# Eight graph and expert layers on one core: gated tiles with weights fetched per tile as stationary operand, and more tile work planned beside the side chains

## The chip, the core and the metric

The kernel runs on one core of a Trainium2 chip. The metric is device time in microseconds (us) for one launch. The core has five engines that work side by side and meet only through semaphores: PE (TensorE, matrix products), DVE (VectorE), ACT (ScalarE), POOL (GpSimd, here the sender of indirect DMAs) and SP (SyncE, here the issuer of most other DMAs). Each works through its own list of instructions in order.

## The reference

Eight layers, A to H, act in turn on `x` (8192 tokens of 128 numbers, float32). The change concerns layers F and H, and what lies between them, G:

```python
# F: top 2 of 8 experts, hidden size 341
h = _silu(flat @ w1[e].T) * (flat @ w3[e].T);  y = h @ w2[e].T
out = sum over the token's two experts of gate * y
# G: a graph convolution per graph of 64 nodes, normalised by degree
out = relu(A_norm @ (H @ W.T + b))
# H: layer norm, top 2 of 8 experts, hidden size 256
h = gelu(xn @ W1[e] + b1[e]);  y = sum over two experts of w * (h @ W2[e] + b2[e])
```

Each layer's input is normalised over the 128 numbers, and its output is added to `x`.

## The kernel before

**Tiles.** A layer with experts is worked in tiles of 128 rows that all belong to one expert. The 64 groups of 128 tokens are split into two halves of 32. For each half the route is computed (which expert, which row, which weight), then POOL sends every token group twice into a row buffer in memory, sorted by expert: 64 indirect DMAs per half (`Dispatch.send`, L1853). SP loads the rows back by pairs of tiles (`ExpertRun.load`, L1920), the engines work on the tile, and POOL sends its 128 results to the place of each token (L2255 in layer F, L2396 in layer H). There are 72 tiles per half in each layer, 144 results in all. `Combine` then loads a group's two results (L2432), adds them to `x` on DVE (L2446, L2454) and takes the statistics for the next norm.

**A gated tile (layer F, `GatedRun`).** PE turns the rows (transpose, L2153); ACT copies them to `xT` (L2205). PE multiplies `xT` as stationary operand with the 341 columns of the expert's up weights (L2160) and of its gate weights (L2168); all experts' weights lie in on-chip memory. ACT takes Silu of the first (L2211), DVE multiplies by the second (L2240). PE transposes the product in three pieces (L2179), ACT copies it out (L2217), PE does the down product in three pieces (L2188), and ACT scales by the token's weight (L2225). Up, gate, transposed tile and down product have one bank of the accumulator each.

**A pair of Gelu tiles (layer H, `GeluRun`).** SP copies each tile's up weights within on-chip memory (L2294), PE turns and multiplies (L2312, L2324), ACT applies Gelu (L2357), PE does the down products (L2334), and DVE both adds the bias (L2375) and scales by the weights (L2382).

**The order.** For layers E to H one planner writes each engine's list on the host: `plan_of_last_layers` (L2934) gives every step an engine, a length, the steps it waits for and a rank, and `Plan.solve` places the steps in time. Only the resulting order goes into the kernel. `Pace` holds the times at which tiles are due. Per half h, `side` plans the *side chain*: combine of F's half, norm, layer G, norm, layer H's logits and route, after which layer H's rows of that half can be sent. `beside` says how many tiles are spread over the 100 units of time of that chain: 16 gated tiles beside the first (L2989), 18 pairs of Gelu tiles beside the second. The tiles left over are due while POOL sends layer H's rows.

## Time and profile before

| | |
|---|---|
| median of 3 runs | 2014.6 us (2014.49 to 2016.9) |
| the profiled execution's own time | 2010.53 us |
| its span, first to last instruction | 2008.8 us |
| busy over the span: PE, DVE, ACT, POOL | 78%, 59%, 46%, 50% |
| mean granted clock of TensorE | 0.869 of full speed |
| moved by DMA | 239.23 MB, 119 GB/s over the span |

A busy share is what the hardware recorded as an engine's own work; for POOL the issue of the next indirect DMA between two recorded ones is not counted. Layers E to H take the span from about 984 us on.

### The profile page before, as it was taken

Reading aid. Unit: us, or ns where it says so; the run is one execution under the profiler, and the core shown is the slowest. Engines: PE = TensorE matmul, PEld = TensorE weight load, DVE = VectorE, ACT = ScalarE, POOL = GpSimd, SP = SyncE. Lnnn points to the kernel's source line nnn. Section 1 sums busy time; section 2 is a strip of 40 time slices with the busy share of each in tenths; the row PEclk is TensorE's granted clock in tenths of the full one; section 3 lists DMA queues with packets and bytes.
Section 4 is the critical chain, followed back from the end, with each engine's and each line's share of the span. In section 5 each row is a group of like instructions: output and inputs, shape, how many; then the busy total and the mean of one; then the engine's idle time right before and its main releaser. Section 6 shows DMA issues by size and latency. Waiting matters only on the chain. (4 is left out here: it accounts for less than half of the span.)

```text
span 2008.8 us, 39977 instructions
## 1 busy us (share of the span) xinstructions
PE 1564.5 (78%) x10918; PEld 1302.6 (65%) x10918; DVE 1190.9 (59%) x3745; ACT 925.0 (46%) x2580; POOL 996.4 (50%) x999
## 2 busy tenths in 40 slices
PE   2999995599929897999675659996889857753782
PEld 1777764499828786999443537775767547743672
DVE  5899985488857865555687653326642147711454
ACT  1444443266525342444585626665756426410230
POOL 2999961766435400111001767772157732577763
PEclk9999995599969997999886669998999968865796
DMA  9970006277637502666420122223122252432775
GB/s 216 257 159 2 2 2 156 68 213 216 200 97 215 168 22 80 191 191 190 141 58 8 52 71 81 77 79 115 38 81 82 62 165 71 126 116 75 225 239 156
DMA packets 237684, 239.23 MB, mean 119 GB/s; under 512 B 51103, under 2 KB 192763, under 8 KB 236323
## 3 DMA queue, kind: packets, MB, share of 16 engines
q1 hardware_dynamic: 211795, 176.70, 33.0%
q0 software_dynamic: 25680, 59.97, 8.9%
q8 instruction: 103, 1.69, 0.4%
q14 instruction: 106, 0.87, 0.1%
HBM read 138.01 MB, written 82.82 MB: 110 GB/s over the span
## 5 line engine op out<-in xcount | busy, mean ns | idle before, releaser
L2255 POOL DMA_INDIRECT dram_F_result<-Z_y,Z_place x144 | 143.6, 997 | 137.3 <-ACT Z_y L2225 103.2
L2396 POOL DMA_INDIRECT dram_H_result<-Z_y,Z_place x144 | 144.7, 1005 | 129.3 <-DVE Z_y L2382 94.2
L1853 POOL DMA_INDIRECT dram_F_rows<-Z_XM,Z_F_rows x128 | 124.3, 971 | 158.3 <-DVE Z_F_rows L1693 119.1
L2240 DVE TENSOR_TENSOR Z_act_h<-Z_h,psum 128x341 f32<-128x341 f32 x144 | 73.6, 511 | 173.6 <-PE psum L2168 155.8
L830 POOL TENSOR_TENSOR all_X<-all_X,all_L_ffn_bo 128x128 f32<-128x128 f32 x64 | 29.1, 455 | 244.0 <-DVE D_lnb L120 244.0
L1853 POOL DMA_INDIRECT dram_H_rows<-Z_XM,Z_H_rows x128 | 122.8, 959 | 44.0 <-issue 39.0
L116 DVE BATCH_NORM_STATS2 all_STATS<-all_X 128x6 f32<-128x128 f32 x512 | 122.4, 284 | 36.6 <-DMA all_X<-in_x 7.8
L2334 PE MATMUL psum<-Hw_w_down,Z_hT 128*128 x576 | 95.2, 320 | 55.0 <-DVE Z_h L2375 52.9
L2188 PEld LDWEIGHTS psum<-Fw_w_down,Z_hT 128*128 128x128 f32 (+1 forms) x864 | 112.6, 197 | 32.7 <-issue 11.0
L2188 PE MATMUL psum<-Fw_w_down,Z_hT 128*128 (+1 forms) x864 | 126.0, 283 | 7.2 <-ACT Z_y L2225 4.4
L2334 PEld LDWEIGHTS psum<-Hw_w_down,Z_hT 128*128 128x128 f32 x576 | 85.3, 227 | 62.0 <-issue 60.6
L351 POOL TENSOR_TENSOR A_k_wide<-A_qk,A_head_of 128x1024 f32<-128x1024 f32 x64 | 121.5, 1898 | 7.8 <-ACT A_qk L309 2.8
L2168 PE MATMUL psum<-Fw_w_gate,Z_xT 128*128 x288 | 112.1, 472 | 7.3 <-DVE Z_act_h L2240 6.6
L2052 ACT ACTIVATE B_hT<-psum,B_wt 128x128 f32<-128x128 f32 x320 | 90.8, 371 | 57.1 <-PE psum L2028 35.7
L2375 DVE TENSOR_TENSOR Z_h<-psum,Hw_b_down 128x128 f32<-128x128 f32 x144 | 40.0, 290 | 129.9 <-DMA dram_H_result<-Z_y,Z_place 71.7
L2160 PE MATMUL psum<-Fw_w_up,Z_xT 128*128 x288 | 110.6, 466 | 2.5 <-ACT Z_xT L2205 1.8
L2111 POOL DMA_INDIRECT dram_B_result<-B_y,B_place x80 | 80.0, 1000 | 63.7 <-DVE B_y L2098 44.8
L2324 PE MATMUL psum<-Z_xT,Hw_b_up 128*128 128x128 f32 x576 | 91.4, 312 | 12.4 <-ACT Z_hT L2357 9.9
L2357 ACT ACTIVATE Z_hT<-psum 128x512 f32<-128x512 f32 x72 | 43.0, 598 | 121.6 <-PE psum L2334 102.8
L1853 POOL DMA_INDIRECT dram_B_rows<-B_XM,B_rows x64 | 62.4, 975 | 73.2 <-DVE B_rows L1811 52.3
L2324 PEld LDWEIGHTS psum<-Z_xT,Hw_b_up 128*128 128x128 f32 x576 | 84.0, 225 | 16.1 <-issue 15.9
L2019 PE MATMUL psum<-B_xT,B_wt 128*128 128x128 f32 x640 | 85.6, 280 | 3.4 <-ACT B_hT L2052 2.4
(416 smaller groups left out, 4472.1 us busy)
## 6 DMA issues: line engine op xcount, KB each, us to landing
D_wt<-dram_D_weights SPq DMA_DIRECT2D x64, 514.0 KB, 3.5
B_wt<-in_L_ffn_tile SPq DMA_DIRECT2D x80, 258.0 KB
Hw_b_up<-Hw_w_up SPq DMA_DIRECT2D x144, 128.0 KB
dram_F_rows<-all_blank SPq DMA_DIRECT2D x1, 9504.0 KB, 66.8
dram_H_rows<-all_blank SPq DMA_DIRECT2D x1, 9504.0 KB, 82.1
Z_xt<-dram_F_rows SPq DMA_DIRECT2D x72, 132.0 KB, 2.3
Z_xt<-dram_H_rows SPq DMA_DIRECT2D x72, 132.0 KB
D_w<-in_L_ffn_Wr POOLq DMA_DIRECT2D x8, 1024.0 KB, 5.4
```

Of the source, the lines that this page charges most:

```text
L116: return dve.bn_stats(STATS[:, bass.ds(t, 1), :].rearrange("p o s -> p (o s)"), tile_of(X, t))
L351: nc.gpsimd.tensor_tensor(k_wide[w % 2][:, :, :], bcast(qk[w][:, 1:2, :], [P, HEADS, P]), bcast(head_of[:, :].unsqueeze(2), [P, HEADS, P]) ...
L1853: pool.indirect_dma_start(self.rows.rearrange("n c -> (n c)").unsqueeze(1), bass.IndirectOffsetOnAxis(ap=self.ROWS[:, t, k:k + 1], axis=0) ...
L2019: last = nc.tensor.matmul(self.pUp[t % 2][:, c * P:(c + 1) * P], self.wt[t % self.W_SLOTS][:, f0:f0 + nf], self.xT[t % 2], start=True, sto ...
L2052: last = nc.scalar.activation(self.hT[t % 2][:, c, :], self.pUp[t % 2][:, c * P:(c + 1) * P], ACT.Relu, bias=self.wt[t % self.W_SLOTS][:, ...
L2160: nc.tensor.matmul(self.pUp[:, 0:m.hidden], self.xT[t % 2], self.w_up[:, bass.ds(e, 1), :].rearrange("p o f -> p (o f)"), start=True, stop ...
L2168: nc.tensor.matmul(self.pGate[:, 0:m.hidden], self.xT[t % 2], self.w_gate[:, bass.ds(e, 1), :].rearrange("p o f -> p (o f)"), start=True, ...
L2188: last = nc.tensor.matmul(self.pY[:, 0:D], self.hT[t % 2][0:nf, c, :], self.w_down[0:nf, bass.ds(e, 1), c, :].rearrange("p o d -> p (o d)" ...
L2255: pool.indirect_dma_start(self.result, bass.IndirectOffsetOnAxis(ap=self.place[v][:, t % 2:t % 2 + 1], axis=0), self.y[u][:, t % 2, :], No ...
L2324: last = nc.tensor.matmul(self.pUp[p % 2][:, at:at + P], self.wt[p % self.W_SLOTS][:, i, f0:f0 + nf], self.xT[p % 2][:, i, :], start=True, ...
L2334: last = nc.tensor.matmul(self.pY[p % 2][:, i * D:(i + 1) * D], self.hT[p % 2][:, i, c, :], self.w_down[:, bass.ds(e, 1), c, :].rearrange( ...
L2396: pool.indirect_dma_start(self.result, bass.IndirectOffsetOnAxis(ap=self.place[v][:, i:i + 1], axis=0), self.y[u][:, i, :], None, bounds_c ...
```

## The change

1. **Gated tiles.** The up and gate weights no longer stay on chip. Host code stacks them as `L2_ffn_tile`, and SP fetches one tile's 128 x 2 x 341 numbers (349 KB) from memory into one of four slots (`wt_F`). A fetch waits until the gate product four tiles earlier is done. The fetched weights are now the stationary operand and `xT` the moving one, in three pieces of 128, 128 and 85 hidden rows. The products so come out with the hidden numbers on the partitions, as the down product needs them: the three transposes and ACT's copy go, DVE writes `hT` itself, and the bank that is set free holds every second down product.
2. **Gelu pairs.** ACT does the two scalings by weight (`weigh`), DVE keeps the bias add.
3. **The plan.** 28 gated tiles instead of 16 are due beside the first side chain; all 36 pairs of H's first half are due by the end of the second; H's first-half combine is due earlier, every 8 units instead of 6. The planner's lengths and waits follow.
4. Unused output code is removed.

```diff
-    per_tile = m.act == "relu"
+    per_tile = m.act != "gelu"
-    w_gate = sc.sb("w_gate", [P, E, H]) if m.gated else None
...
 class GatedRun(ExpertRun):
+        def load_weights(t):
+            e = experts.of(t, 0)
+            if t == 0:
+                self.room_free(sp)
+            if t >= self.W_SLOTS:
+                sp.wait_ge(self.gate_done, t - self.W_SLOTS + 1)
+            sp.dma_start(self.wt[t % self.W_SLOTS][:, :, :],
+                         self.weights_of[bass.ds(e, 1), :, :, :].rearrange("o p a f -> (o p) a f")
+                         ).then_inc(self.w_in[t % self.W_SLOTS], 16)
...
+        def product(t, a, bank):
+            for c, (f0, nf) in enumerate(m.chunks):
+                last = nc.tensor.matmul(bank[0:nf, c * P:(c + 1) * P], self.wt[t % self.W_SLOTS][:, a, f0:f0 + nf],
+                                        self.xT[t % 2], start=True, stop=True)
+            return last
...
-            nc.tensor.matmul(self.pUp[:, 0:m.hidden], self.xT[t % 2],
-                             self.w_up[:, bass.ds(e, 1), :].rearrange("p o f -> p (o f)"),
-                             start=True, stop=True)._wait_ge(self.xT_ready, t + 1).then_inc(self.up_done, 1)
+            product(t, 0, self.pUp).then_inc(self.up_done, 1)
...
-        def turn_h(t):
-            pe.wait_ge(self.act_ready, t + 1)
...
-            if t >= 1:
-                pe.wait_ge(self.y_ready, t)
+            if t >= 2:
+                pe.wait_ge(self.y_ready, t - 1)
...
-            dve.tensor_tensor(self.act_h[t % 2], self.h[t % 2], self.pGate[:, 0:m.hidden],
-                              ALU.mult).then_inc(self.act_ready, 1)
+            dve.tensor_tensor(self.hT[t % 2], self.h[t % 2].rearrange("p (c q) -> p c q", c=n),
+                              self.pGate[:, 0:n * P].rearrange("p (c q) -> p c q", c=n), ALU.mult).then_inc(self.hT_ready, 1)
...
 class GeluRun(ExpertRun):
+        def weigh(p):
+            u = p % self.SLOTS
+            self.slot_free(act, p)
+            act.wait_ge(self.down_read, p + 1)
+            for i in range(2):
+                last = nc.scalar.activation(self.y[u][:, i, :], self.yc[p % 2][:, i, :], ACT.Copy,
+                                            scale=self.weight[u][:, i:i + 1])
+            last.then_inc(self.y_ready, 1)
...
-            dve.wait_ge(self.down_read, p + 1)
-            for i in range(2):
-                last = dve.tensor_scalar(self.y[u][:, i, :], self.yc[p % 2][:, i, :], self.weight[u][:, i:i + 1], None,
-                                         ALU.mult)
-            last.then_inc(self.y_ready, 1)
...
 def plan_of_last_layers():
-    beside = 16
+    beside = 28
...
-    beside = 18
-    gelu.run(3, start, start + 8)
-    gelu.run(beside, start + 8, start + 8 + chain)
     routed = start + 8 + chain
-    left = half_tiles(0) // 2 - 3 - beside
-    end = routed + 2.56 * (half[1] + left)
-    gelu.run(left, routed, end)
+    end = routed + 2.56 * half[1]
+    gelu.run(half_tiles(0) // 2, start, routed)
...
-    plan_combine(plan, "H", 0, lambda g: end + 14 + 6.0 * g)
+    plan_combine(plan, "H", 0, lambda g: routed + 10 + 8.0 * g)
```

The order that follows, at three places. In it, `dram_F_rows` and `dram_H_rows` are a layer's sorted rows, `dram_F_result` and `dram_H_result` its results, `Z_part` a group's results on their way back, `Z_xt` a pair's rows, and `Z_wt_F` a gated tile's weights; xN is the number of like instructions in a row.

POOL, from layer F's last row sends to layer H's first, before:

```order
L1853 DMA dram_F_rows<-Z_XM,Z_F_rows 2433024x1 x2
L2255 DMA dram_F_result<-Z_y,Z_place 16384x128 x29
L1853 DMA dram_H_rows<-Z_XM,Z_H_rows 2433024x1 x4
L2255 DMA dram_F_result<-Z_y,Z_place 16384x128
L1853 DMA dram_H_rows<-Z_XM,Z_H_rows 2433024x1 x2
```

and now:

```order
L1850 DMA dram_F_rows<-Z_XM,Z_F_rows 2433024x1 x2
L2256 DMA dram_F_result<-Z_y,Z_place 16384x128 x40
L1850 DMA dram_H_rows<-Z_XM,Z_H_rows 2433024x1 x4
L2256 DMA dram_F_result<-Z_y,Z_place 16384x128
L1850 DMA dram_H_rows<-Z_XM,Z_H_rows 2433024x1 x2
```

Eleven more results of layer F stand between the two (40 for 29), and one more ahead of them: 102 results ahead of layer H's first rows, where 90 stood.

POOL, from layer F's last results to the end, before:

```order
L1853 DMA dram_H_rows<-Z_XM,Z_H_rows 2433024x1 x2
L2255 DMA dram_F_result<-Z_y,Z_place 16384x128 x9
L2396 DMA dram_H_result<-Z_y,Z_place 16384x128 x34
L1853 DMA dram_H_rows<-Z_XM,Z_H_rows 2433024x1 x8
L2396 DMA dram_H_result<-Z_y,Z_place 16384x128 x2
L1853 DMA dram_H_rows<-Z_XM,Z_H_rows 2433024x1 x4
...
L1853 DMA dram_H_rows<-Z_XM,Z_H_rows 2433024x1 x4
L2396 DMA dram_H_result<-Z_y,Z_place 16384x128 x84
```

and now:

```order
L2256 DMA dram_F_result<-Z_y,Z_place 16384x128
L1850 DMA dram_H_rows<-Z_XM,Z_H_rows 2433024x1 x2
L2256 DMA dram_F_result<-Z_y,Z_place 16384x128 x7
L2401 DMA dram_H_result<-Z_y,Z_place 16384x128 x62
L1850 DMA dram_H_rows<-Z_XM,Z_H_rows 2433024x1 x64
L2401 DMA dram_H_result<-Z_y,Z_place 16384x128 x82
```

Twenty-eight results of layer H moved ahead of the 64 row sends of its second half, and none is left between these.

SP, where the combine of layer F's first half is loaded, before:

```order
L1920 DMA Z_xt<-dram_F_rows 128x2x132 x42
L2432 DMA Z_part<-dram_F_result 128x512 x6
L1920 DMA Z_xt<-dram_F_rows 128x2x132
L2432 DMA Z_part<-dram_F_result 128x512 x2
L1920 DMA Z_xt<-dram_F_rows 128x2x132
L2432 DMA Z_part<-dram_F_result 128x512 x8
L1920 DMA Z_xt<-dram_F_rows 128x2x132
```

and now:

```order
L2437 DMA Z_part<-dram_F_result 128x512 x6
L1868 TENSOR_LOAD Z_F_tile_e
L1868 ISA x2
L2149 REGISTER_ALU
L2149 ISA
L2149 DMA Z_wt_F<-in_L_ffn_tile 128x682
...
L2149 DMA Z_wt_F<-in_L_ffn_tile 128x682
L2437 DMA Z_part<-dram_F_result 128x512 x2
```

Weight fetches, each with a wait for a gate product, now stand between the loads of the combine.

## Rows read from the trace of the kernel before

**Rows 1.** Busy time by stretch: length, engines (instructions), granted clock, DMA share, GB/s.
```profile
core 0: us, PE busy (x) PEld busy (x) DVE busy (x) ACT busy (x) POOL busy (x), PEclk, DMA share, GB/s
410.00:500.00 90.00, 87.59 (x756) 84.97 (x755) 74.99 (x249) 58.43 (x223) 63.32 (x64) 1.00 0.79 219
1196.40:1344.90 148.50, 148.28 (x887) 113.38 (x886) 48.03 (x141) 94.58 (x250) 112.59 (x115) 1.00 0.27 78
1368.70:1468.70 100.00, 73.15 (x480) 59.59 (x478) 76.37 (x270) 66.03 (x158) 17.32 (x17) 0.93 0.26 76
1468.70:1622.90 154.20, 141.73 (x772) 107.10 (x773) 34.31 (x106) 81.52 (x217) 115.14 (x118) 0.91 0.27 78
1622.90:1747.10 124.20, 85.32 (x616) 79.07 (x614) 87.11 (x346) 62.02 (x135) 34.67 (x34) 0.86 0.40 127
1747.10:1861.60 114.50, 58.05 (x266) 50.68 (x266) 22.99 (x106) 13.75 (x28) 87.28 (x90) 0.56 0.31 96
1861.60:1981.10 119.50, 86.55 (x648) 80.80 (x648) 58.31 (x240) 34.02 (x72) 84.15 (x84) 0.87 0.68 206
```

**Rows 2.** POOL's timeline: start, us, line, operation, operands, idle time before and releaser.
```profile
1365.37 0.98 POOL L2255 DMA_INDIRECT dram_F_result<-Z_y,Z_place  x1 [0.30 <-issue]
...
1627.18 0.98 POOL L2396 DMA_INDIRECT dram_H_result<-Z_y,Z_place  x1 [4.29 <-DVE Z_y L2382]
...
1747.15 0.96 POOL L1853 DMA_INDIRECT dram_H_rows<-Z_XM,Z_H_rows  x1 [3.60 <-issue]
1748.41 0.96 POOL L1853 DMA_INDIRECT dram_H_rows<-Z_XM,Z_H_rows  x1 [0.30 <-issue]
...
1978.79 0.98 POOL L2396 DMA_INDIRECT dram_H_result<-Z_y,Z_place  x1 [0.31 <-issue]
1980.08 0.98 POOL L2396 DMA_INDIRECT dram_H_result<-Z_y,Z_place  x1 [0.30 <-issue]
```

**Rows 3.** PE's timeline over one gated tile of layer F.
```profile
1353.90 0.49 PE L2179 MATMUL psum<-all_ident,Z_act_h 128*128 128x128 f32 x3
1354.23 0.74 PE L2160 MATMUL psum<-Fw_w_up,Z_xT 128*128 x2
1354.80 0.74 PE L2168 MATMUL psum<-Fw_w_gate,Z_xT 128*128 x2
...
1356.16 0.49 PE L2179 MATMUL psum<-all_ident,Z_act_h 128*128 128x128 f32 x3
```

**Rows 4.** PE's timeline in layer B, weights fetched from memory per tile.
```profile
431.34 1.06 PE L2019 MATMUL psum<-B_xT,B_wt 128*128 128x128 f32 x8
432.23 1.06 PE L2028 MATMUL psum<-Bw_w_down,B_hT 128*128 x8
```

**Rows 5.** Groups, first side stretch: line, operation, shapes, count, busy us, mean ns.
```profile
L2240 DVE TENSOR_TENSOR Z_act_h<-Z_h,psum 128x341 f32<-128x341 f32 x14 | 7.1, 506 | 3.1 <-PE psum L2168 2.6 <-ACT Z_h L2211 0.5
...
L2217 ACT ACTIVATE Z_hT<-psum 128x384 f32<-128x384 f32 x15 | 7.3, 487 | 1.2 <-PE psum L2179 1.1
...
L2225 ACT ACTIVATE Z_y<-psum,Z_weight 128x128 f32<-128x128 f32 x16 | 5.9, 369 | 4.9 <-PE psum L2188 4.8
```

**Rows 6.** Groups of DVE and ACT, second side stretch.
```profile
L2375 DVE TENSOR_TENSOR Z_h<-psum,Hw_b_down 128x128 f32<-128x128 f32 x34 | 9.0, 286 | 3.5 <-PE psum L2334 1.6 <-issue 1.2 <-DVE Z_place L1940 0.3
...
L2382 DVE TENSOR_SCALAR Z_y<-Z_h,Z_weight 128x128 f32<-128x128 f32 x34 | 8.5, 292 | 0.6
...
L2357 ACT ACTIVATE Z_hT<-psum 128x512 f32<-128x512 f32 x20 | 12.0, 598 | 9.1 <-PE psum L2324 7.3 <-PE psum L2334 1.7
...
L2350 ACT ACTIVATE Z_xT<-psum 128x256 f32<-128x256 f32 x20 | 7.6, 381 | 16.2 <-PE psum L2312 16.2
```

**Rows 7.** Waits, us in total, times, longest: layer B; then first side stretch.
```profile
PE psum L2019 <- DMA B_wt<-in_L_ffn_tile: 1.0, 1, 1.0
...
SPq L1912 <- PE psum L2153: 40.0, 6, 12.3
...
DVE all_adj L2643 <- DMA all_adj<-in_adjT: 4.6, 5, 1.4
```

More of the change, by code:

```diff
@@ L1018, in expert_weights @@
         loads.append((w_up[:, e, :], g_in[m.src + "_up"][e].rearrange("e d f -> d e f")))
-        if m.gated:
-            loads.append((w_gate[:, e, :], g_in[m.src + "_up3"][e].rearrange("e d f -> d e f")))
     for c, (f0, nf) in enumerate(m.chunks):
@@ L1030, in expert_weights @@
     loads = [(dst, src, loaded) for dst, src in loads]
-    return (w_up, w_gate, w_down, b_up, b_down), loaded, loads
+    return (w_up, w_down, b_up, b_down), loaded, loads
 SENDS = 8
@@ L1480, in __init__ @@
         self.nc, self.m, self.logits, self.bank = nc, m, logits, bank
-        self.w_up, self.first_row = weights[0], weights[3]
+        self.w_up, self.first_row = weights[0], weights[2]
         self.loaded, self.n_loads = loaded, n_loads
@@ L1887, in __init__ @@
         self.h = [sc.sb(f"h{u}", [P, self.HALF_ROW]) for u in range(2)]
-        self.act_h = [sc.sb(f"act_h{u}", [P, self.HALF_ROW]) for u in range(2)]
         self.hT = [sc.sb(f"hT{u}", [P, 4, P]) for u in range(2)]
@@ L2135, in sp @@
     def sp(self, sp):
+        experts = TileExperts(sp, self.m, self.TILE_E, self.route.routed)
         def load(t):
@@ L2177, in turn_h, with gate @@
+        def gate(t):
+            if t >= 1:
                 pe.wait_ge(self.hT_ready, t)
-            for c, (f0, nf) in enumerate(m.chunks):
-                last = nc.tensor.transpose(self.pH[0:nf, c * P:(c + 1) * P], self.act_h[t % 2][:, f0:f0 + nf],
-                                           self.ident[:, :])
-            last.then_inc(self.h_turned, 1)
+            product(t, 1, self.pGate).then_inc(self.gate_done, 1)
         def down(t):
             e = experts.of(t, 1)
-            if t >= 1:
-                pe.wait_ge(self.y_ready, t)
+            if t >= 2:
+                pe.wait_ge(self.y_ready, t - 1)
@@ L2193, in down @@
             last.then_inc(self.down_done, 1)
-        return phases(None, turn, None, up, None, gate, None, turn_h, None, down)
+        return phases(None, turn, None, up, None, gate, None, None, None, down)
     def act(self, act):
@@ L2224, in finish @@
             act.wait_ge(self.down_done, t + 1)
-            nc.scalar.activation(self.y[u][:, t % 2, :], self.pY[:, 0:D], ACT.Copy,
+            nc.scalar.activation(self.y[u][:, t % 2, :], self.pY[t % 2][:, 0:D], ACT.Copy,
                                  scale=self.weight[u][:, t % 2:t % 2 + 1]).then_inc(self.y_ready, 1)
-        return phases(None, None, turn, None, silu, None, None, None, turn_h, None, finish)
+        return phases(None, None, turn, None, silu, None, None, None, None, None, finish)
     def dve(self, dve):
@@ L2234, in activate @@
             if t == 0:
-                dve.memset(self.pH[P // 2:P, 2 * P:3 * P], 0.0).then_inc(self.cleared, 1)
+                for bank in (self.pUp, self.pGate):
+                    dve.memset(bank[P // 2:P, 2 * P:3 * P], 0.0).then_inc(self.cleared, 1)
             dve.wait_ge(self.gate_done, t + 1)
@@ L2809, in plan_gated @@
         early = lambda p, pairs, odd=1: ("xF", p, 2 * (pair - pairs) + odd)
+        half = int(t >= first_tile(1))
         if t % 2 == 0:
@@ L2849, in plan_gelu @@
         plan.add(k(7), "PE", 0.92, [k(6), k(8, 2)], rank=r[7])
-        plan.add(k(10), "DVE", 0.34, [k(0), k(9, 2 * slots), k(8, slots)] + ([("xF", 11, last)] if p == 0 else []), rank=r[10])
-        plan.add(k(8), "DVE", 1.25, [k(7), k(10), k(9, slots)], rank=r[8])
-        plan.add(k(9), "POOL", 2.56, [k(8)], seen=4.7, rank=r[9])
+        plan.add(k(10), "DVE", 0.34, [k(0), k(9, 2 * slots), k(12, slots)] + ([("xF", 11, last)] if p == 0 else []), rank=r[10])
+        plan.add(k(8), "DVE", 0.62, [k(7), k(12, 2)], rank=r[8])
+        plan.add(k(12), "ACT", 0.78, [k(8), k(10), k(9, slots)], rank=r[12])
+        plan.add(k(9), "POOL", 2.56, [k(12)], seen=4.7, rank=r[9])
 def plan_combine(plan, m, h, due):
@@ L3192, in last_layers @@
         ring = ExpertRing(sc)
+        wt_F = [sc.sb(f"wt_F{u}", [P, 2, EXPERTS["F"].hidden]) for u in range(GatedRun.W_SLOTS)]
         part = [sc.sb(f"part{u}", [P, 2, GT, D]) for u in range(Combine.PARTS)]
@@ L3343, in program @@
                 layer_norm(nc, "lnE", STATS, MEAN, R, SHIFT=SHIFT)
-        if STAGES[-1] not in EXPERTS:
-            with nc.Block() as block:
-                @block.sync
-                def _(sp):
-                    sp.dma_start(out.rearrange("(t p) d -> p t d", p=P), X[:, :, :]).then_inc(x_out, 16)
-                    sp.wait_ge(x_out, 16)
 def kernel(**inputs):
```

82 lines of the change are left out of this document (37 added, 45 removed).

## The prediction

> **What bounds the kernel now.** I read the table by stretches first, because the share of busy time over the whole span hides that layers F and H alternate between two kinds of stretch [rows 1]. From 1196 to 1345 us, 1469 to 1623 and 1747 to 1981 POOL sends rows or results without a pause: the timeline shows one row send every 1.26 us (1747.15, 1748.41) and one result every 1.29 (1978.79, 1980.08), of which only 0.96 to 0.98 is the busy share [rows 2]. From 1469 to 1623 us it sent 118 in 154.2 us, 1.307 each. In those stretches POOL sets the end, and PE, ACT and DVE only have to keep up.
>
> Between them lie the two side stretches, 1345 to 1469 and 1623 to 1747 us, in which one half's results are combined, normalised, convolved and routed. POOL sends 29 and 34 results there and is otherwise idle, since no rows exist before the route is done. DVE carries the chain: 76.4 of 100 us from 1368.7, against 73.2 of PE and 66.0 of ACT; in the second, 87.1 of 124.2 against 85.3 and 62.0 [rows 1]. So a result sent during a side stretch is free, and each one sent later costs 1.29 us.
>
> **What the change does to POOL.** The order is fixed on the host, so it can be counted. Ahead of layer H's first rows stand 102 results of F (62 and 40) where 90 stood (61 and 29): 12 results leave the stretch from 1469 us. At its 1.307 us that is **-15.7**. Ahead of H's second rows stand 62 results where 34 stood. From there to the last result POOL has 64 rows and 82 results instead of 64 and 110: 64 x 1.26 + 82 x 1.29 = 186 us of sends instead of 223. Before, the stretch took 234 us (1747.1 to 1981.1): 11 us were stalls, all in the last piece (84 results, 108.4 us of sends in 119.5). After the change the second half of H no longer overlaps the sends of rows, except for the last 5 pairs (10 results, 12.9 us). These cover the way of the first new pair: rows landing, load, turn, product, Gelu, product, two more steps, where POOL sat idle 4.3 us before layer H's very first result (1627.18) with rows landed and loaded long before [rows 2]; with landing, load and an idle PE I take about 12. PE is nearly idle for 80 us by then. It was granted 0.56 of full speed in that stretch before, and I expect the lower level, 1.2 GHz, for the first pairs. H's first-half combine also moves together with the start of the second half. I take stalls of 16 instead of 11, with ends 8 and 24, so 202 instead of 234: **-32**.
>
> **What it does to a gated tile.** Before, one tile holds PE for 2.26 us (1353.90 to 1356.16): three transposes 0.33, up 0.57, and 1.36 for gate, turn and down [rows 3]. Up and gate now load the weights as stationary operand, three products each of 128 moving columns. The nearest rows are layer B's, made in this form with weights from memory: four such products in 0.89 us (431.34 to 432.23), 0.22 each, so 0.67 [rows 4]. The tile becomes 2.26 - 0.33 + 2 x 0.10 = 2.13: the transposes go, and up and gate cost 0.1 more each. ACT loses the 0.49 us eviction of the transposed tile, and DVE's product grows from 341 to 384 columns, 0.51 to 0.57 [rows 5]. The Trainium skill, "TensorE: Matmul & The Clock Gate", section "LDWEIGHTS (loading the stationary operand)", speaks against this swap: a load costs P/1.2 ns for P columns of stationary operand, however little is then streamed through it. An estimate from that figure is 107 ns for each of the four further loads of a tile, 0.43 us if none is hidden, and a tile of 2.26 - 0.33 + 0.43 = 2.36; the whole sum would be about 7 us worse. Rows 4 show the loads hidden behind the products.
>
> Each tile also fetches 349 KB. Before, POOL sent 61 results (by the order) in the 148.5 us from 1196.4, a tile per 2.43 us. At that pace the weights are 144 GB/s on the 78 of before, 222 in all; layer B ran at 219 GB/s, and in 90 us PE waited 1.0 us for its weights [rows 1, 7]. I cost the fetch at nothing in the POOL stretches, with the four slots (some 9 us of lead) as cover, and 5 us at most in the first 20 us of the first side stretch, where the combine's loads come on top.
>
> **First side stretch.** From the last row send at 1344.9 to the last first-half result at 1365.37 us took 20.5 us, at PE's pace after the first four [rows 2]. A tile 0.13 us shorter, and the lead that a PE with 2.13 us a tile gains on POOL's 2.43 in the stretch before (it had none: 148.3 of 148.5 us busy), save some 5 us (ends 0 and 8). Against that, twelve more tiles lie beside the chain. DVE: 12 x 0.57 + 18 x 0.06 = 7.9 us on 76.4. PE: 12 x 2.13 - 18 x 0.13 = 23.2 on 73.2, so 96 of 100 us [rows 1]. ACT loses 18 evictions of 0.49, 9 us, which pays for most of the twelve added tiles [rows 5]. The chain grows by between 0 (all in idle time) and 23 (none); I take 9, just above DVE's own growth, since DVE is the engine of the chain. Together **+4**, ends -8 and +20.
>
> **Second side stretch.** H's finish is split: DVE keeps the bias add (0.57 a pair), and the two scalings go to ACT. On DVE 14 more finishes cost 14 x 0.57 = 8.0, and 17 pairs of scalings fall away, 17 x 0.58 = 9.9: nothing [rows 6]. ACT gains 14 turns and Gelus (0.98) and 31 pairs of scalings; the nearest row, F's scaling out of the accumulator, gives 0.37 each [rows 5, 6]: 13.7 + 22.9 = 37 us on 62.0, 99 of 124. PE gains some 15 pairs of eight products of 0.22 and two turns, about 30 on 85.3. ACT and PE become the fullest engines, and a step of the chain must now queue behind tile work on both. Lower end 0 (DVE's balance), upper end 20 (PE's 115 us at 80% busy). I take **+8**, nearer DVE's row, as it still holds most steps of the chain.
>
> **Sum.** -15.7 - 32 + 4 + 8 = -35.7 us on the span of 2008.8. The profiled run took 2010.5 us, 4.1 less than the median of 2014.6, a difference I carry over unchanged: 2014.6 - 35.7 = 1979.
>
> **Rivals.**
> 1. *The side chains pay much of it back.* With PE at 96 of 100 us and ACT at 99 of 124, the chains take +14 and +17 instead of +4 and +8: -15.7 - 32 + 31 = -17, **1998**. For it: the fills just worked out. Against: no stretch before combines such fills with a chain, and tile work is planned into gaps.
> 2. *The chains hardly notice.* They take -3 and +1, and the last piece's stalls stay at 11: -15.7 - 37 - 2 = -54, **1960**. For it: DVE's unchanged load in the second stretch, and a PE kept at 2.4 GHz (0.93 and 0.86 granted before).
> 3. *SP's queue, slower than before.* Each weight fetch waits on SP for the gate product three tiles back, and the combine's and adjacency's loads stand behind it in the same queue. Sixteen loads in the first side stretch held back one tile interval each (100 us / 30 tiles = 3.3) cost 53 us: +17, **2032**. It decides from 36 / 16 = 2.2 us a load. For it: SP already waited 40.0 us there for turns [rows 7]. Against: in spite of those waits DVE lost only 4.6 us to adjacency loads [rows 7].
> 4. *The weights come late, no change.* The Trainium skill's page "Trainium Kernel Development and Optimization", section "Key Constraints", says that DMAs of all queues interleave on the same 16 engines. As a mechanism here: with 0.25 us lost on each of 144 tiles the gain is gone, **2015**. Layer B's 219 GB/s speaks against it.
>
> **How the numbers follow.** Forecast 0.60, rival 1 0.18, rival 2 0.11, rival 3 0.06, rival 4 0.05. The forecast's own ends are near -50 and -20. The range reaches down into rival 2 and up past rival 1: 1962 to 2000, leaving out rivals 3 and 4 and half of rival 2. About 0.2%, 4 us, is what a measurement of this kernel can tell from no change: rivals 3 and part of 1 and 4 lie outside or at it, so faster 0.88, same 0.05, slower 0.07.
>
> **What would show it.** POOL's results before H's first and second row sends (102, 62), sent at the old pitch; tile pitch 2.1 us in the stretch after the last F rows; side stretches of about 128 and 132 us instead of 124 and 124; from H's second row send to the last result 202 us. It is wrong if PE waits for the weights' slots, if SP's loads for combine or adjacency reach DVE late, or if the POOL idle after the second row sends is far over 5 us.

## The result, and the profile after

The changed kernel takes 1991.0 us (median of 4 runs, 1982.89 to 1996.36) against 2015.75 beside it: a ratio of 0.9873, 95% interval 0.9838 to 0.9908. Its profiled run took 1990.01 us, with a span of 1988.2 against 2008.8, 20.6 less. The prediction was 1979, range 1962 to 2000: faster as forecast, and inside the range, but with 25 us gained instead of 36.

Busy time by stretch after the change, columns as in [rows 1]; the stretches are cut at POOL's sends:

```profile
core 0: us, PE busy (x) PEld busy (x) DVE busy (x) ACT busy (x) POOL busy (x), PEclk, DMA share, GB/s
...
1196.40:1344.10 147.70, 145.64 (x1266) 140.18 (x1266) 52.16 (x146) 67.47 (x198) 110.68 (x114) 1.00 0.81 236
1356.90:1480.20 123.30, 103.26 (x837) 98.29 (x836) 87.88 (x306) 74.17 (x187) 32.07 (x32) 0.93 0.55 165
1480.20:1614.50 134.30, 101.43 (x787) 93.56 (x788) 26.92 (x78) 45.96 (x126) 102.27 (x106) 0.92 0.59 174
1614.50:1757.60 143.10, 112.99 (x876) 106.68 (x876) 91.68 (x379) 92.42 (x227) 63.13 (x64) 0.90 0.49 152
```

POOL's timeline of the same run, as in [rows 2]: the last first-half result of F, H's first row send, F's last result, the first row send of H's second half, the first result of that half, the longest stall, the last result.

```profile
1356.94 0.98 POOL L2256 DMA_INDIRECT dram_F_result<-Z_y,Z_place  x1 [0.30 <-issue]
...
1480.18 0.96 POOL L1850 DMA_INDIRECT dram_H_rows<-Z_XM,Z_H_rows  x1 [0.30 <-issue]
...
1614.48 0.98 POOL L2256 DMA_INDIRECT dram_F_result<-Z_y,Z_place  x1 [0.30 <-issue]
...
1757.56 0.96 POOL L1850 DMA_INDIRECT dram_H_rows<-Z_XM,Z_H_rows  x1 [0.30 <-issue]
...
1851.92 0.98 POOL L2401 DMA_INDIRECT dram_H_result<-Z_y,Z_place  x1 [0.99 <-ACT Z_y L2366]
...
1870.71 0.98 POOL L2401 DMA_INDIRECT dram_H_result<-Z_y,Z_place  x1 [5.86 <-ACT Z_y L2366]
...
1959.32 0.98 POOL L2401 DMA_INDIRECT dram_H_result<-Z_y,Z_place  x1 [0.30 <-issue]
```

Ahead of the longest stall PE waited for rows:

```profile
1868.24 0.69 PE L2313 MATMUL psum<-all_ident,Z_xt 128*128 128x128 f32 x2 [5.38 <-DMA Z_xt<-dram_H_rows]
```

Such sends cut layers F to H of any of these kernels into five stages: the *lead* (last row send of F to its last first-half result), *S1* (from there to H's first row send), *R1* (to F's last result), *S2* (to the first row send of H's second half) and *R2* (to the last result). All stages in us, from POOL's timelines; "first add" is the time from the start of S1 to the first addition of the combine on DVE, "ahead" the number of F's results ahead of H's first-half rows and of H's results ahead of its second-half rows:

| run | lead | S1 | first add | ahead | R1 | S2 | R2 | ratio to before |
|---|---|---|---|---|---|---|---|---|
| before | 21.4 | 103.4 | 5.5 | 90, 34 | 153.2 | 125.2 | 232.9 | 1 |
| changed | 12.9 | 123.2 | 12.6 | 102, 62 | 134.3 | 143.1 | 201.8 | 0.9873 [0.9838, 0.9908] |
| e1_gated16 | 12.9 | 114.2 | 11.3 | 90, 62 | 152.0 | 144.4 | 202.1 | 0.9941 [0.9920, 0.9962] |
| e2_gelu_left | 12.9 | 122.1 | 10.4 | 102, 36 | 134.2 | 126.0 | 235.5 | 0.9961 [0.9946, 0.9976] |
| e3_weigh_dve | 12.9 | 120.7 | 10.4 | 102, 62 | 134.3 | 154.8 | 200.2 | 0.9929 [0.9900, 0.9959] |
| e4_slots8 | 12.9 | 122.8 | 13.0 | 102, 62 | 134.3 | 140.4 | 201.7 | 0.9854 [0.9825, 0.9882] |
| e5_thin | 12.9 | 118.6 | 6.7 | 102, 62 | 134.3 | 143.4 | 201.8 | 0.9861 [0.9831, 0.9892] |
| e6_route_first | 12.9 | 116.5 | 10.4 | 98, 52 | 143.6 | 139.0 | 216.8 | 0.9930 [0.9908, 0.9952] |
| e7_gated36 | 12.9 | 127.4 | 9.5 | 109, 62 | 125.2 | 146.8 | 202.0 | 0.9885 [0.9845, 0.9925] |
| e8_free_sp | 12.9 | 118.2 | 8.1 | 102, 62 | 134.3 | 142.1 | 202.9 | 0.9863 [0.9815, 0.9910] |
| e9_combine_first | 12.9 | 120.7 | 6.9 | 102, 62 | 134.3 | 144.6 | 203.5 | 0.9885 [0.9856, 0.9913] |
| e10_gated48 | 12.9 | 141.6 | 12.4 | 118, 62 | 113.8 | 142.4 | 202.5 | 0.9842 [0.9802, 0.9883] |
| e11_old_tile | 21.4 | 120.7 | 5.5 | 101, 62 | 135.8 | 146.7 | 203.8 | 0.9900 [0.9864, 0.9937] |
| e12_both | 12.9 | 127.8 | 6.7 | 112, 62 | 121.2 | 140.3 | 201.7 | 0.9827 [0.9806, 0.9849] |

Stages that an edit does not touch show how far one profile can be trusted: with the same tiles, R1 agrees within 0.1 us and R2 within 2.1; S1 lies between 120.7 and 123.2 in four kernels with 28 tiles and the fetches in front, S2 between 140.3 and 146.8 in ten with 31 pairs and the scalings on ACT. The first addition itself lies between 9.5 and 13.0 in the kernels with the fetches in front. A few us in one profile's S1 or S2 are no finding.

Of the changed kernel's 20.6 us, POOL's stages gave 18.9 (R1) and 31.1 (R2), the lead 8.5; S1 took back 19.8 and S2 17.9.

**Where S1's 19.8 us lie.** The four windows run from the last first-half result to the first output of the convolution added to `x`, to the last such output, to the route, and to the first row send. Before:

```profile
1365.40:1399.00 33.60, 19.71 (x111) 15.74 (x109) 24.25 (x82) 17.11 (x42) 7.36 (x7) 0.80 0.51 157
1399.00:1435.10 36.10, 30.45 (x226) 26.33 (x225) 29.57 (x108) 29.91 (x76) 3.93 (x4) 1.00 0.14 35
1435.10:1454.50 19.40, 18.10 (x124) 14.61 (x124) 9.98 (x41) 14.63 (x34) 4.20 (x5) 1.00 0.15 41
1454.50:1468.70 14.20, 8.19 (x44) 5.56 (x42) 13.31 (x46) 6.71 (x14) 3.76 (x4) 0.98 0.14 37
```

After:

```profile
1356.90:1400.20 43.30, 31.15 (x225) 29.48 (x225) 27.38 (x91) 19.04 (x48) 9.98 (x10) 0.80 0.66 214
1400.20:1438.60 38.40, 35.13 (x301) 33.46 (x300) 32.05 (x114) 30.62 (x81) 8.62 (x8) 1.00 0.43 121
1438.60:1460.40 21.80, 20.09 (x180) 19.73 (x180) 11.25 (x45) 14.41 (x35) 5.96 (x6) 1.00 0.50 141
1460.40:1480.20 19.80, 16.89 (x138) 15.63 (x136) 17.19 (x59) 10.10 (x25) 7.51 (x8) 1.00 0.61 168
```

The combine grew by 9.7 us, the convolution by 2.3, the logits by 2.4, the route by 5.6. In the convolution PE went from 84% to 91% busy; in the logits it was as full before (93%) as after (92%) and had 2.0 us more to do. In the route DVE's work grew by 3.9 us. The chain of work that ended last, at the head of S1 (start, us, what), shows both the new tile and what the combine waits for:

```profile
1358.59 1.33 PE psum L2171 x12
1359.92 0.67 PE psum L2194 x6
1360.59 0.11 PE psum L2166
1360.70 1.34 PE psum L2171 x12
1362.38 0.34 SPq L2149
1362.83 0.38 SPq L1916
1363.27 0.34 issue
1363.70 0.33 SPq L2437
1364.08 5.44 DMA Z_part<-dram_F_result
1369.54 0.70 DVE Z_part L2451
```

A gated tile is 1.33 + 0.67 + 0.11 = 2.11 us, against 2.26 in [rows 3]. SP issues a weight fetch (L2149) at 1362.38, as soon as the gate product (L2171) that it waited for is done, then a load of rows, and only then the combine's first load (L2437), which takes 5.44 us to land. The groups of DMA issues (count, size, median us from issue to landing) show the same for more of these loads; after, from 1355 to 1376 us, and before, from 1364 to 1376:

```profile
Z_part<-dram_F_result SPq DMA_DIRECT2D x12, 256.0 KB, 5.3
```

```profile
Z_part<-dram_F_result SPq DMA_DIRECT2D x10, 256.0 KB, 3.8
```

PE itself waited once for weights in S1, 4.7 us; whether that lengthened the chain is not shown.

```profile
1374.76 1.65 PE L2171 MATMUL psum<-Z_xT,Z_wt_F 128*128 128x128 f32 x6 [4.71 <-DMA Z_wt_F<-in_L_ffn_tile]
```

In the route, tile steps (L2241) now stand between the chain's own on DVE; the second row is one that also waits:

```profile
1463.23 0.55 DVE L2241 TENSOR_TENSOR Z_hT<-Z_h,psum 128x384 f32<-128x384 f32 x1
...
1471.71 0.55 DVE L2241 TENSOR_TENSOR Z_hT<-Z_h,psum 128x384 f32<-128x384 f32 x1 [0.41 <-ACT Z_h L2217]
1472.18 0.42 DVE L1674 TENSOR_TENSOR Z_z<-Z_cum,Z_steps 128x256 f32<-128x256 f32 x1
```

**S2's 17.9 us** split the same way, by DVE's timelines: 7.2 up to the first output of the convolution, 3.6 in the convolution, nothing in the logits (-0.5), 7.5 in the route, where DVE adds the bias of nine pairs between the steps. The route before:

```profile
1730.10:1747.15 17.05, 11.37 (x92) 10.47 (x91) 14.82 (x51) 6.78 (x12) 3.94 (x5) 1.00 0.46 148
```

and after:

```profile
1733.00:1757.60 24.60, 22.30 (x189) 21.38 (x188) 19.64 (x80) 16.98 (x41) 16.87 (x19) 1.00 0.54 167
```

DVE has 4.8 us more to do in it, and PE, with twice the instructions, is busy 91% of it.

### The profile page after: what moved, and what is told of

It is laid out like the page before. It is cut to its first block, busy times and chain, and to the rows that moved or that the text cites. A ratio compares the mean times of both kernels' runs of the same rounds, so it can differ in the third digit from the quotient of the medians.

```text
span 1988.2 us, 40979 instructions
## 1 busy us (share of the span) xinstructions
PE 1512.4 (76%) x11638; PEld 1331.7 (67%) x11638; DVE 1157.5 (58%) x3602; ACT 899.7 (45%) x2580; POOL 995.5 (50%) x999
## 4 chain that ended last, share of the span: by engine, by line
PE 20%; POOL 6%; DVE 6%; DMA 6%; issue 5%; SPq 4%; ACT 3%; DVEq 0%; POOLq 0%; ACTq 0%
PE psum L2171 6%; POOL dram_H_rows L1850 4%; PE psum L2194 3%; DMA Z_xt<-dram_H_rows 2%; PE psum L1441 2%; SPq L2295 2%; PE psum L2325 2%; POOL dram_F_result L2256 1%; PE psum L2335 1%; DMA Z_part<-dram_H_result 1%; PE psum L1433 1%; SPq L2437 1%; PE psum L1289 1%; DMA Z_part<-dram_F_result 1%; PE psum L2166 1%
## 5 line engine op out<-in xcount | busy, mean ns | idle before, releaser
L2171 PE MATMUL psum<-Z_xT,Z_wt_F 128*128 128x128 f32 (+1 forms) x1728 | 232.5, 283 | 23.5 <-DVE Z_hT L2241 12.3
L2171 PEld LDWEIGHTS psum<-Z_xT,Z_wt_F 128*128 128x128 f32 (+1 forms) x1728 | 206.6, 184 | 31.0 <-DVE Z_hT L2241 16.2
L2241 DVE TENSOR_TENSOR Z_hT<-Z_h,psum 128x384 f32<-128x384 f32 x144 | 79.7, 553 | 150.3 <-PE psum L2171 122.7
L2313 PE MATMUL psum<-all_ident,Z_xt 128*128 128x128 f32 x144 | 32.7, 313 | 131.9 <-DMA Z_xt<-dram_H_rows 129.3
L1935 DVE TENSOR_TENSOR Z_weight<-Z_xt 128x2 f32<-128x2 f32 x144 | 22.9, 160 | 164.0 <-DMA Z_xt<-dram_H_rows 91.4
L2313 PEld LDWEIGHTS psum<-all_ident,Z_xt 128*128 128x128 f32 x144 | 19.2, 160 | 136.7 <-DMA Z_xt<-dram_H_rows 119.8
L2217 ACT ACTIVATE Z_h<-psum 128x384 f32<-128x384 f32 x144 | 70.8, 492 | 81.9 <-PE psum L2171 53.6
L2224 ACT ACTIVATE Z_y<-psum,Z_weight 128x128 f32<-128x128 f32 x144 | 51.3, 367 | 106.5 <-PE psum L2194 77.4
L2366 ACT ACTIVATE Z_y<-Z_h,Z_weight 128x128 f32<-128x128 f32 x144 | 49.5, 395 | 95.5 <-DMA dram_H_result<-Z_y,Z_place 85.8
L2335 PE MATMUL psum<-Hw_w_down,Z_hT 128*128 x576 | 84.1, 294 | 8.5 <-DVE Z_h L2385 5.7
```

Source lines behind the costliest of these rows:

```text
L2171: last = nc.tensor.matmul(bank[0:nf, c * P:(c + 1) * P], self.wt[t % self.W_SLOTS][:, a, f0:f0 + nf], self.xT[t % 2], start=True, stop=True)
L2217: nc.scalar.activation(self.h[t % 2], self.pUp[:, 0:len(m.chunks) * P], ACT.Silu).then_inc(self.h_ready, 1)
L2241: dve.tensor_tensor(self.hT[t % 2], self.h[t % 2].rearrange("p (c q) -> p c q", c=n), self.pGate[:, 0:n * P].rearrange("p (c q) -> p c q", ...
L2335: last = nc.tensor.matmul(self.pY[p % 2][:, i * D:(i + 1) * D], self.hT[p % 2][:, i, c, :], self.w_down[:, bass.ds(e, 1), c, :].rearrange( ...
```

## The experiments

The theory, from these tables: POOL's terms hold, and the side chains lengthen because tile work lies beside them. The rival: the weight fetches delay the chain, by their bytes or by their place in SP's queue.

**e1: 16 gated tiles beside the first chain.**

```diff
-    beside = 28
+    beside = 16
```

> The changed kernel with 16 gated tiles due beside the first side chain, as before the change, instead of 28; all else as changed. In the changed kernel the stretch from the last first-half result to layer H's first row send was 123.2 us (103.4 before), the first added result came 12.6 us into it (5.4 before), and the route took 19.7 us (14.3 before). Theory, the tiles beside the chain are the price: the stretch falls by about 16, to 105 to 109 us, the route to 14 to 15.5; the 12 tiles come back behind the row sends (+15.7 there), and the total stays within 5 us of the changed kernel's 1991. Rival, the weight fetches are the price (they stand ahead of the combine's loads in the queue and on the same engines): the first added result still comes at 11 to 13 us, the stretch only falls to 113 to 117, and the total is 1995 to 2002.

S1 114.2, R1 152.0, total 2006.4 (ratio 0.9941). The twelve tiles cost S1 9.0 us, 0.75 each, and save POOL 17.7. S1 and the late first addition are in the rival's ranges, the route is back as the theory said, and the total is worse than either's. The same four windows:

```profile
1360.60:1401.50 40.90, 21.91 (x160) 20.13 (x158) 25.84 (x88) 14.78 (x36) 6.90 (x7) 0.75 0.59 188
1401.50:1436.20 34.70, 28.68 (x235) 26.59 (x236) 28.89 (x102) 28.18 (x73) 5.08 (x5) 1.00 0.34 90
1436.20:1460.60 24.40, 21.99 (x154) 21.36 (x153) 11.05 (x45) 13.64 (x29) 4.54 (x5) 0.79 0.33 89
1460.60:1474.80 14.20, 7.96 (x60) 6.91 (x58) 13.31 (x46) 5.76 (x12) 3.11 (x4) 0.95 0.39 105
```

With fewer tiles the route is back at 14.2 and the convolution below what it was before the change. The combine is still 7.3 us longer than before, and the logits took 24.4 us at a granted clock of 0.79, longer than with more tiles at 1.00 (154 instructions in 22.0 us of PE against 180 in 20.1). So 0.75 a tile is a price after a rebate: the extra tiles went with a higher clock.

**e4: eight slots for weights.**

```diff
-    W_SLOTS = 4
+    W_SLOTS = 8
+            if t >= 4:
+                sp.wait_ge(self.w_in[t % 4], 16 * (t // 4))
```

> The changed kernel with eight slots for gated weights instead of four, so that SP hardly ever waits for a gate product before a fetch; the order on every engine is unchanged. In the changed kernel SP waited 41.8 us for gate products between 1355 and 1481 us, and the combine's and adjacency's loads stood behind those waits. Theory, the tiles' work on PE, ACT and DVE is the price: the first added result comes earlier (6 to 8 us into the stretch instead of 12.6), but PE and DVE are as full as before, so that the stretch keeps 118 to 123 of its 123.2 us, and the total is 1986 to 1991. Rival, SP's waits are the price: the stretch falls to 110 or less, and the total to 1978 or less.

Nothing moved: first addition 13.0, S1 122.8, ratio 0.9854. But the edit did not do what its expectation says: the planner, told of eight slots, put the fetches earlier in SP's list, and SP waited as before (waits of SP's queue in S1: us in total, times, longest):

```profile
SPq L2151 <- PE psum L2173: 33.3, 23, 4.0
```

It says nothing on SP's waits; e8 was made for that.

**e5: fewer bytes.** From the fifth tile on, a fetch brings only 32 columns of each weight.

```diff
+            few = slice(0, self.m.hidden if t < self.W_SLOTS else 32)
-            sp.dma_start(self.wt[t % self.W_SLOTS][:, :, :],
+            sp.dma_start(self.wt[t % self.W_SLOTS][:, :, few],
```

> The changed kernel, in which from the fifth tile on a fetch brings 32 of the 341 columns of each of the two weights (33 KB instead of 349 KB); the fetches, their waits and the products stay as many and as long, only the weights beyond those columns are left as an earlier tile's, so the gated results are not the layer's. It takes away the bytes alone. Theory, engines' work is the price: the stretch from the last first-half result to layer H's first row send stays at 119 to 123 of 123.2 us and the total at 1986 to 1991. Rival, the traffic of the weights slows the combine's loads (5.4 and 7.1 us each at its start) and row sends: the stretch falls to 115 or less and the total to 1980 or less.

S1 118.6, between the two and next to the theory's 119: the first addition comes 6.7 us into S1 instead of 12.6,

```profile
1368.69 0.69 DVE L2452 TENSOR_TENSOR Z_part<-Z_part 128x512 f32<-128x512 f32 x1 [1.09 <-DMA Z_part<-dram_F_result]
```

and of these 5.9 us 4.6 are left at its end, 2.1 against the shortest S1 of the kernels alike. The gated results are not the layer's here. R1 is the same to 0.1 us, so in the row-send stretch the bytes cost nothing. The total did not move beyond its interval.

**e6: the routes first.**

```diff
-        plan_route(plan, "H", h, start + chain - 16)
+        plan_route(plan, "H", h, start - 100)
```

> The changed kernel, in which the planner puts the steps of layer H's two routes ahead of any tile step that is ready at the same time; numbers of tiles beside the chains unchanged. In the changed kernel the routes took 19.7 and 24.6 us (14.3 and 17.0 before), with six tile steps of DVE between the first's steps and more between the second's. Theory, tile steps standing between the route's steps on DVE are what it pays there: routes of about 15 and 17 us, total 1991 - 12 = 1979 (ends 1977 and 1985). Rival, the route waits for ACT's and PE's tile work instead (the exponentials and counts): the routes stay over 18 and 22, and the total at 1987 to 1991.

The routes fell to 14.2 and 16.3 us, as the theory said, and the kernel became slower, 2006.0 us. The steps that made room belong to tiles: 4 and 10 results slipped behind the rows (98, 52), S1 and S2 gained 6.7 and 4.1, R1 and R2 lost 9.3 and 15.0. The theory had left out that each engine has one list: a step put ahead in it puts a tile behind.

**e2: the second side chain as before.**

```diff
-    gelu.run(half_tiles(0) // 2, start, routed)
+    beside = 18
+    gelu.run(3, start, start + 8)
+    gelu.run(beside, start + 8, start + 8 + chain)
...
+    gelu.run(left, routed, end)
...
-    plan_combine(plan, "H", 0, lambda g: routed + 10 + 8.0 * g)
+    plan_combine(plan, "H", 0, lambda g: end + 14 + 6.0 * g)
```

> The changed kernel with the second side chain planned as before the change: 3 and 18 pairs of Gelu tiles up to its end, the other 15 and the first-half combine of layer H while POOL sends rows. In the changed kernel the stretch from the last result of F to H's second row send was 143.1 us (125.2 before), and from there to the last result 201.8 (232.9 before). Theory, each pair beside the chain costs the chain about what two gated tiles did (9.0 us for 12 tiles, 0.75 each): 14 pairs are 21 us, the stretch falls to 120 to 125, POOL's last stretch grows by about 36 less what stalls it saves, to 230 to 238, and the total is 2000 to 2008. Rival, the scalings that went to ACT are the price, not the number of pairs: the stretch stays at 133 or more, and the total is 2012 or more.

S2 126.0, R2 235.5, total 2010.1 (0.9961): the theory's stages, with S2 1 and the total 2 us above its ranges. Thirteen pairs fewer stood ahead; they cost the chain 17.1 us, 0.66 a result, and save POOL 33.7, 1.30 a result. S2 is that of before (125.2), with the scalings on ACT: the split finish shows no price of its own, and the pairs account for the growth.

**e3: the scalings back on DVE.**

```diff
-        return {2: turn, 6: gelu, 12: weigh}
+        return {2: turn, 6: gelu}
...
+                last = dve.tensor_scalar(self.y[u][:, i, :], self.yc[p % 2][:, i, :], self.weight[u][:, i:i + 1], None,
+                                         ALU.mult)
```

> The changed kernel with layer H's two scalings by weight back on DVE, as before the change; the numbers of tiles beside the chains as changed. Theory, DVE carries the side chain, so that work given to ACT is what makes room for 31 pairs: 31 pairs of scalings at 0.58 us are 18 us on DVE, and the second side stretch grows from 143.1 to between 150 and 160, the total from 1991 to between 1998 and 2008. Rival, ACT is as much in the way as DVE is: the stretch keeps 139 to 146 us and the total 1987 to 1994.

S2 154.8, total 2001.2, as the theory said. S2 in e2 and in e3 (columns as above):

```profile
1616.90:1743.00 126.10, 96.95 (x642) 90.66 (x642) 81.05 (x316) 71.90 (x172) 36.99 (x38) 0.79 0.40 125
```

```profile
1615.30:1770.10 154.80, 114.91 (x870) 107.22 (x870) 106.12 (x439) 75.52 (x163) 63.96 (x64) 0.92 0.45 140
```

In e3 DVE works 14.4 us more and ACT 16.9 less than in the changed kernel, and the stretch grows by 11.7: DVE's work is in the chain's way, and what ACT was spared brought little back.

**e7 and e10: 36 and 48 gated tiles beside the first chain.** The edit is that of e1.

> The changed kernel with 36 gated tiles due beside the first side chain instead of 28. From 16 to 28 the stretch grew from 114.2 to 123.2 us, 0.75 a tile, and the stretch of row sends behind it fell from 152.0 to 134.3, 1.47 a tile. Theory, the chain's price a tile stays under POOL's: the stretch grows by 6 to 130, the next falls by 10.5 to 12, and the total is 1985 to 1987. Rival, PE is full at 28 (103.3 of 123.3 us busy), and each further tile costs its own PE time of 2.1 us: the stretch grows by 15 to 17, to 138 to 140, and the total is 1994 to 1997.

> The changed kernel with 48 gated tiles due beside the first side chain instead of 28. At 36 the stretch was 127.4 us (123.2 at 28) and the row-send stretch behind it 125.2 (134.3), with PE busy 114.3 of 127.4 us. Theory, PE is nearly full at 36: 12 more tiles need 12 x 2.1 = 25 us of PE, of which 13 are idle, so that the stretch grows by 12 to 25, to 139 to 152, against some 14 us less behind it, and the total is 1988 to 2001. Rival, the price a tile of the last step (0.53 us) holds: the stretch grows by 6 to 134 and the total is 1980 to 1984.

S1 in e7 and in e10:

```profile
1357.10:1484.50 127.40, 114.27 (x965) 110.60 (x963) 91.99 (x316) 80.46 (x206) 38.66 (x39) 0.96 0.61 183
```

```profile
1360.00:1501.60 141.60, 134.56 (x1153) 131.28 (x1152) 97.77 (x338) 91.40 (x236) 48.50 (x48) 0.98 0.68 198
```

At 36 the price a result was 4.2 / 7 = 0.60 us, under even the theory's 0.75, against 9.1 / 7 = 1.30 on POOL; seven results moved, not eight, and the total of 1990.1 is above the theory's 1987. At 48 the price was 14.2 / 9 = 1.58 against 11.4 / 9 = 1.27, and S1 is in e10's theory's range (139 to 152). PE is busy 84% of S1 at 28, 90% at 36 and 95% at 48. S1's spread of 2.5 us is some 0.3 a result: the price clearly rises, but that it has passed POOL's at 48 is not certain. In total neither can be told from 28 (1990.1 and 1987.9): S1 and R1 together are 4.9 and 2.1 us less.

**e8 and e9: SP's waits, and its order.** e8 is e4 with the planner left at four slots:

```diff
-        plan.add(k(13), "SP", 0.6, [k(5, GatedRun.W_SLOTS), last_step("rF%d" % half, Route.STEPS), ("eE", 15, NG - 1)], seen=3.8, rank=r[13])
+        plan.add(k(13), "SP", 0.6, [k(5, 4), last_step("rF%d" % half, Route.STEPS), ("eE", 15, NG - 1)], seen=3.8, rank=r[13])
```

e9 is e4 with six fetches held back in the plan:

```diff
+    for t in range(first_tile(1) + 8, first_tile(1) + 14):
+        plan.tasks[("xF", 13, t)]["after"].append(("cF0", 0, 2))
```

> The changed kernel with eight slots for gated weights while the planner still spaces the fetches as for four, so that SP does not wait for a gate product before a fetch. (With the planner told of eight slots SP's list ran further ahead, and it still waited 33.3 us for gate products.) Theory, SP's waits cost nothing, since its loads are early: SP's wait for gate products is under 5 us in the first side stretch, which keeps 119 to 124 us of its 123.2, and the total is 1988 to 1994. Rival, the loads of combine and adjacency that stand behind those waits are what the chain waits for: the stretch falls to 115 or less, the total to 1984 or less.

> The changed kernel with eight slots for gated weights, and six of the fetches that stood ahead of the combine's first loads in SP's queue put behind them; no waits or bytes are taken away. With the bytes of the fetches gone the first added result came 6.7 us after the last first-half result instead of 12.6, and the stretch fell by 4.6. Theory, that gain can be had by the order alone: first added result at 7 to 9 us, the stretch at 117 to 120 us instead of 123.2, the total 1985 to 1988. Rival, the bytes slow the loads wherever they stand, or the tiles miss their weights later: the first added result at 10 or more, or the stretch at 122 or more, the total 1989 to 1993.

SP's waits in S1 (before, SP waited there for the turns of [rows 7]), in the changed kernel and in e8:

```profile
SPq L2149 <- PE psum L2171: 35.8, 22, 4.6
SPq L2541 <- PE psum L2605: 17.8, 8, 4.0
```

```profile
SPq L1908 <- PE psum L2168: 34.1, 9, 8.1
SPq L2543 <- PE psum L2607: 24.6, 8, 4.9
```

In e8 the waits for gate products are gone, and SP waits for turns (L1908) and the adjacency buffers instead. The first addition came 8.1 us into S1, and S1 was 118.2: 5.0 less, between theory and rival. In e9 the first addition came at 6.9 us, as the theory said; but S1 was 120.7, between the two and no less than in e3, where the fetches stand in front, and the total, 1993.1, is the rival's.

SP's timelines tell queue and bytes apart. The first six loads of the combine before, in the changed kernel, in e5 and in e8 (start, us to issue all six):

```profile
1367.55 2.71 SPq L2432 DMA_DIRECT2D Z_part<-dram_F_result  x6
```

```profile
1363.70 2.73 SPq L2437 DMA_DIRECT2D Z_part<-dram_F_result  x6
```

```profile
1364.85 2.71 SPq L2438 DMA_DIRECT2D Z_part<-dram_F_result  x6
```

```profile
1357.86 2.71 SPq L2439 DMA_DIRECT2D Z_part<-dram_F_result  x6
```

From the start of S1 that is 2.2, 6.8, 2.9 and 2.6 us, and from there to the first addition 3.3, 5.8, 3.8 and 5.5 (in e8 DVE was busy up to it, in the others it waited for the load). So of the 7.1 us by which the changed kernel's first addition is later than before, 4.6 are SP's queue and 2.5 come after the issue. Thin fetches take back 2.0 of the 2.5, so these are the bytes; but e5 moved the issue as well, by 3.9. Of all this 0 to 5 us are left at the end of S1, against the 120.7 to 123.2 of the kernels alike.

**e11: the old tile under the new plan.** The kernel before, with the changed `plan_of_last_layers`, `plan_gelu` and `weigh`.

```diff
-    beside = 16
+    beside = 28
...
+        return {2: turn, 6: gelu, 12: weigh}
```

> The kernel before, with the changed kernel's plan (28 gated tiles, 36 pairs, the earlier combine of layer H) and with the scalings on ACT, but with its own gated tiles: weights kept on chip, three transposes and ACT's copy. Theory, the new form of the tile is worth the lead of the first half's last results (12.9 us after the last row send instead of 21.4) less the bytes that it brings in (4.6): here 21 us to the last first-half result, then 119 to 124 to layer H's first rows, and a total of 1994 to 2002. Rival, the new form brings nothing beyond the plan, since PE's 0.13 us a tile and the lead are taken back by the fetched bytes: the two stretches together 134 to 138 as in the changed kernel (136.1), the total 1987 to 1993.

Lead 21.4, S1 120.7, total 2000.6: the theory's three numbers. Lead and S1 together are 142.1, against 136.1 with the new tile. So the plan and the scalings on ACT make most of the gain (0.9900), and the new tile some 6 us here; the totals' intervals overlap. S1:

```profile
1372.40:1493.10 120.70, 106.30 (x666) 85.66 (x664) 84.50 (x295) 84.75 (x212) 30.68 (x30) 0.94 0.26 76
```

There are no weight fetches in this kernel, and the first addition comes at 5.5 us as before the change. Yet S1 is 17.3 us longer than before, with eleven results more: 1.57 a result, at a PE that is 88% busy. Tile work alone lengthens the chain by that much, so the fetches are not needed to explain S1's growth; and a result of the old tile costs more there than the 0.75 that e1 gives for the new one.

**e12: e8 with 40 tiles.**

> The changed kernel with eight slots for gated weights, their fetches still spaced as for four, and 40 gated tiles due beside the first side chain instead of 28. With the slots alone the first side stretch was 118.2 us instead of 123.2; with 36 tiles it was 127.4 and the row-send stretch behind it 125.2 instead of 134.3, the sum 4.9 less. Theory, the two add up: first side stretch 125 to 128, the next 119 to 123, the total 1978 to 1983, 0.981 to 0.984 of the kernel before. Rival, both draw on the same idle time of PE: side stretch 130 to 134, the total 1986 to 1990, 0.985 to 0.987.

S1 127.8, R1 121.2, ratio 0.9827: the theory's case (the 1985.8 us are above its figure, but the kernel before took 2020.4 beside it). It is the lowest ratio of all; its interval still touches that of the changed kernel, so that it is shown faster than the kernel before, and not than the changed one.

## Why the prediction was right, and where it was wrong

- **POOL's terms were right, the stalls in part by luck.** 102 and 62 results stand ahead, as counted. R2 was forecast at 202 and is 201.8; 186 us are sends, so the stalls are 15.8, and 16 were taken. They do not lie where the prediction worked them out: the first new pair's result waited only 1.0 us (1851.92), since the ten results before it covered its way as it said, while some 10 us of stalls lie between 1863 and 1885. There PE waited 5.38 us for a load of rows, while the combine of H's first half was being loaded. That the combine would move there the prediction named without a figure. R1 gave 18.9 instead of 15.7: a stall of 3.3 us that stood at its head before (a result at 1477.14) is gone.
- **The tile was right, the lead too small.** 2.13 forecast, 2.11 measured. An estimate from the Trainium skill's page "TensorE: Matmul & The Clock Gate", section "LDWEIGHTS (loading the stationary operand)", was 2.36 if no load were hidden; the 2.11 of the trace leave no room for them, so they are hidden. The lead fell by 8.5 us instead of 5, to POOL's pace (ten results at 1.29).
- **The fetch cost nothing in the row-send stretches**, as said: 236 GB/s from 1196 to 1344, where PE waited for no weights, and e5's R1. Rival 4 is out. At the head of S1 the prediction named "5 us at most" and then put nothing of it into its +4. It made the first addition 7.1 us later, of which 0 to 5 are left in S1. The Trainium skill's page "DMA: Bandwidth & Descriptors", section "Queues, rings and completion order", says that each engine takes one queue's descriptors in ring order. A combine load behind a fetch and a load of rows, 5.8 us from issue to addition instead of 3.3, fits that; a mere sharing of bandwidth would look alike here.
- **The first chain's +4 failed.** It was -5 for the lead and +9 for S1; measured were -8.5 and +19.8, together 11.3. Two runs split the 11.3, in two orders. By e1, the new tile with as many results as before gives +2.3, and the twelve results +9.0. By e11, eleven more results on the old tile give +17.3, and the new tile -6.0. In the first order the 9 is right, and the lead's gain is lost in S1, whose first addition comes 5.8 us later and whose logits take 5.0 more at the lower clock. In the second the lead's 5 is right, and the 9 is half of what it should be. The 9.0 of e1 owes something to that clock, so that a hit there is luck. In either order the reason given, "just above DVE's own growth, since DVE is the engine of the chain", does not hold: DVE had 10.8 us more to do in S1, and S1 grew by 19.8. Of this 9.7 are in the combine, which starts late, 5.6 in the route, where a tile's step in DVE's list is waited out, and 4.7 in convolution and logits, where PE is 91 to 92% busy. That the chain waits for PE there is argued from this share and not shown: DVE's waits for the logits fell, from 6.4 to 3.1 us.
- **The second chain's +8 was too small too**: 17.9, and e2 gives the pairs 17.1 of it. "Nearer DVE's row" was wrong: DVE had 4.5 us more to do. The upper end of 20, worked out from PE's fill, was close, but 7.5 of the growth lie in the route, with tile steps in DVE's list and PE 91% busy at once, and no run parts these two. That the scalings moved to ACT pay for themselves was right: e3 loses 11.7 us without.
- **Rival 1 came nearest**, at +11.3 for lead and S1 together and +17.9, where it had +14 and +17. It ended at 1998 and the kernel at 1991: R1 gave 3 us more and the chains took 2 less, and the profiled run is 1 us under the median where it was 4 before.
- **Rival 3** is real in kind (SP's queue), but at 4.6 us for the first load and at most 5 in all, not 53: in S1 DVE waited 4.9 us for the combine's loads and 3.6 for adjacency (1.4 and 4.6 before). The fetch waits for the gate product four tiles back, not three.
- **The tests named beforehand**: the numbers of results ahead and R2 came out as said; the side stretches were 136.1 and 143.1 us instead of 128 and 132. Two signs of being wrong came up: the combine's loads reached DVE late, and PE waited for weights, 4.7 us in S1.

## What to carry to other kernels

Work laid into the gaps of a dependent chain is not free: it has a price per piece, which rises as the shared engines fill. For the new tile it was 0.6 to 0.75 us a result while PE was busy up to 90% of the stretch and 1.6 at 95%; for the old tile, with 2.26 us of PE and one more copy on ACT, it was 1.6 at 88%. Compare it with what the piece costs where it would lie otherwise (1.3 us on POOL); near the crossing the total is flat, and moving more gains nothing that could be measured. A sum over the one engine that carries the chain fell short in both stretches here (9 and 8 us for 19.8 and 17.9): it left out the other shared engines and the first loads. And a load that the chain starts with should not stand behind an issue that waits: here that held it up by 4.6 us.
